# A routed slot gather by an on-chip index, fewer shared tiles ahead of the slots, and a shorter order in linear attention

## The edit

Attention: `gram` first adds two constant products into its banks (a scaled identity, and the constant of the denominator), so the addition on VectorE goes; `sums` is one product with ones that leaves the denominator on every partition; the reciprocal is taken of all 256 columns, and `spread` goes. `mixed` comes ahead of the earlier pair's `mix_turn` and `project`.

Routing: normalized rows go to `xn_dram` by plain DMAs. VectorE compares each row's place with the slot bounds and makes 18 one-hot tiles; 18 products on PE (`select`) give, for each place, which row it holds and its gate. GpSimd gathers each slot's rows from `xn_dram` by that index. The filling and scattering of `slot_dram`, its reads, and the loaded tail of each row go. Six shared down tiles run ahead of the slots, not seven; the spin there goes. `y_dram` holds first and second choices in two halves. Three high parts of the expert weights are made sooner on ScalarE, and their low parts on GpSimd.

```diff
@@ SyncE
-            sp_.wait_ge(slot_out, 2 * TF * 16)
-            for s in range(2):
-                sp_.dma_start(sl_x[:, s, :], slot_dram[s * P:(s + 1) * P, 0:C]).then_inc(sl_ld[s], 16)
-            sp_.dma_start(tail[:, :, :], slot_dram[:, C:ROW].rearrange("(s p) c -> p s c", p=P)).then_inc(ld_tail, 16)
...
+            for i0, i1 in ((0, EARLY), (EARLY, TF - 1)):
+                sp_.wait_ge(n2, i1)
+                for j in range(2):
+                    rows = xn_dram[j * T + i0 * P:j * T + i1 * P, :].rearrange("(i p) c -> p i c", p=P)
+                    sp_.dma_start(rows, xn2[:, i0:i1, :]).then_inc(xn_out, 16)
...
@@ GpSimd
+            pool.wait_ge(n2, TF)
             for e in POOL12:
                 low(w12, w12l, w12h, e, e)
...
-                    pool.indirect_dma_start(
-                        out=slot_dram, out_offset=bass.IndirectOffsetOnAxis(ap=posu[0:n, j, i:i + 1], axis=0),
-                        in_=xn2[0:n, i, :], in_offset=None).then_inc(slot_out, 16)
...
+            def gather(s):
+                if s >= 2:
+                    pool.wait_ge(sl_tx, s - 1)
+                pool.indirect_dma_start(
+                    out=sl_x[:, s % 2, :], out_offset=None, in_=xn_dram,
+                    in_offset=bass.IndirectOffsetOnAxis(ap=idx[:, s:s + 1], axis=0),
+                    bounds_check=2 * T - 1, oob_is_err=False).then_inc(sl_ld[s % 2], 16)
...
+            for s in range(4):
+                gather(s)
             for s in range(SLOTS):
+                if s + 4 < SLOTS:
+                    gather(s + 4)
                 pool.wait_ge(sl_yr, s + 1)
...
@@ VectorE, attention
-                dve.tensor_tensor(mm2[:, j, :], mm2[:, j, :], ident2[:, :, :].rearrange("p k c -> p (k c)"), ALU.add).then_inc(at_m2, 1)
...
+            def inverse(b):
+                j = b % 2
+                dve.wait_ge(at_z, b + 1)
+                dve.reciprocal(zr[:, j, :], ps[:, j, C:2 * C]).then_inc(at_r, 1)
...
@@ VectorE, routing, between the shared steps
+            def pick_rows(k):
+                dve.tensor_scalar(pick[:, k, :], row_no[:, :], row_of[:, k:k + 1], None, ALU.is_equal).then_inc(rt_pick, 1)
...
+            for k in range(4):
+                pick_rows(k)
+            shared_h(KS + 9)
+            for k in range(4, 10):
+                pick_rows(k)
...
@@ TensorE, attention
+                for b in (2 * gp, 2 * gp + 1):
+                    pe.matmul(ps[:, b % 2, 0:C], ident[:, :], diag, start=True, stop=False, skip_group_check=True)
+                    pe.matmul(ps[:, b % 2, C:2 * C], many[:, :], diag, start=False, stop=False, skip_group_check=True)
+                pe.wait_ge(sp_q, SOFT_OF[gp][-1] + 1)
...
-                for v in nxt[0:2]:
+                for v in nxt[0:1]:
                     layer2(v)
                 sums(2 * gp)
                 sums(2 * gp + 1)
-                for v in nxt[2:]:
+                for v in nxt[1:]:
                     layer2(v)
+                mixed(gp)
                 if gp >= 1 and nxt:
                     mix_turn(gp - 1)
-                spread(2 * gp)
-                spread(2 * gp + 1)
-                if gp >= 1 and nxt:
                     project(gp - 1)
-                mixed(gp)
...
@@ TensorE, slots
+            def select(k):
...
+                pe.wait_ge(rt_pick, 2 + k + 1)
+                n = rows_of(k % TF)
+                pe.matmul(ps[:, 4, SUMS:SUMS + 2 * SLOTS], pick[0:n, k, :],
+                          what[0:n, k, :, :].rearrange("p v s -> p (v s)"),
+                          start=(k == 0), stop=(k == 2 * TF - 1), skip_group_check=True).then_inc(rt_sum, 1)
...
-            for i in range(BEFORE_SLOTS):
+            for i in range(BEFORE_SLOTS - 1):
                 shared_down(i)
-            spin(14, 3)
             x_turn(0, 0, 0)
+            shared_down(BEFORE_SLOTS - 1)
```

More of the change, by code:

```diff
@@ L67, in fused_layer @@
     mix_dram = nc.dram_tensor("mix_dram", [B, HEADS * N * HD], F32, kind="Internal").ap()
-    slot_dram = nc.dram_tensor("slot_dram", [SLOTS * P, ROW], F32, kind="Internal").ap()
+    xn_dram = nc.dram_tensor("xn_dram", [2 * T, C], F32, kind="Internal").ap()
     y_dram = nc.dram_tensor("y_dram", [2 * T, C], F32, kind="Internal").ap()
@@ L138, in fused_layer @@
         assert over[0] >= a0 + E * KH * C * 4
-        xn2 = place("xn2", [P, TF, ROW], where=over)
+        at_xn2 = [over[0], over[0] + TF * C * 4]
+        xn2 = place("xn2", [P, TF, C], where=over)
+        pick = nc.alloc_sbuf_tensor_at("pick", [P, 2 * TF, P], F32, offset=at_xn2[0])
+        sl_xTh = place("sl_xTh", [P, 2, C], F32R, where=at_xn2)
+        sl_xTl = place("sl_xTl", [P, 2, C], F32R, where=at_xn2)
+        sl_y = place("sl_y", [P, 2, C], where=at_xn2)
+        sl_s = place("sl_s", [P, 2, H], where=at_xn2)
         m1 = place("m1", [P, TF], where=over)
@@ L151, in fused_layer @@
         base = place("base", [P, E], where=over)
+        what = place("what", [P, 2 * TF, 2, SLOTS], where=over)
         g0 = at[0]
@@ L162, in fused_layer @@
         wTl1 = nc.alloc_sbuf_tensor_at("wTl1", [P, 4, KC, C], F32R, offset=l0)
-        mm2 = place("mm2", [P, 2, C])
-        zs = place("zs", [P, 2, KC])
-        zr = place("zr", [P, 2, KC])
         mm3 = place("mm3", [P, 2, C])
+        zr = place("zr", [P, 2, C])
         og = place("og", [P, 2, C])
@@ L195, in fused_layer @@
         qkb = place("qkb", [P, 2 * C])
+        many = nc.alloc_sbuf_tensor_at("many", [P, P], F32, offset=at[0])
         posb = place("posb", [P, C])
+        cmps = nc.alloc_sbuf_tensor_at("cmps", [P, SLOTS, E], F32, offset=at[0])
         tokb = place("tokb", [P, C])
@@ L201, in fused_layer @@
         assert hs0 + KS * SW * 4 <= w0
[L202 to L206, removed]
+        over = [hs0, hs0 + KS * SW * 4]
         sl_h = place("sl_h", [P, 2, H], where=over)
@@ L209, in fused_layer @@
         sl_hTl = place("sl_hTl", [P, 2, KH * P], F32R, where=over)
-        sl_y = place("sl_y", [P, 2, C], where=over)
         sl_x = place("sl_x", [P, 2, C])
@@ L219, in fused_layer @@
         ident2 = place("ident2", [P, KC, P])
[L220 to L227, removed]
         gb = place("gb", [P, C])
         pb = place("pb", [P, C])
+        after = [at_blocks, at[0]]
+        reach = place("reach", [P, 2 * TF, SLOTS + 1], where=after)
+        inside = place("inside", [P, 2 * TF, SLOTS], where=after)
+        posf = place("posf", [P, 2, TF], where=after)
+        adr = place("adr", [P, TF, E], where=after)
         cb = place("cb", [P, 3, KC])
         eps = place("eps", [P, 1])
-        empty = place("empty", [P, ROW])
         st = place("st", [P, TA, 6])
@@ L240, in fused_layer @@
         slot_no = place("slot_no", [P, SLOTS])
-        tok_no = place("tok_no", [P, TF])
-        tail = place("tail", [P, SLOTS, ROW - C])
-        twice = place("twice", [P, SLOTS])
+        row_y = place("row_y", [P, 2, TF])
+        row_no = place("row_no", [P, P])
+        slot_at = place("slot_at", [P, SLOTS + 1])
+        fetched = place("fetched", [P, SLOTS])
+        odds = place("odds", [P, 2, TF])
+        slot1 = place("slot1", [P, 2 * TF])
+        row_of = place("row_of", [P, 2 * TF])
         gate = place("gate", [P, SLOTS])
         idx = place("idx", [P, SLOTS], U32)
-        posu = place("posu", [P, 2, TF], U32)
+        prd = place("prd", [P, 2, TF, E])
+        upto = place("upto", [P, E])
         esl = place("esl", [P, SLOTS])
@@ L258, in fused_layer @@
         ld_hb = sem("ld_hb")
-        ld_tail = sem("ld_tail")
-        h_out, slot_zero = sem("h_out"), sem("slot_zero")
+        ld_w3 = sem("ld_w3")
+        h_out = sem("h_out")
         mix_out = [sem(f"mix_out{b}") for b in range(B)]
-        slot_out, o_r, o_out = sem("slot_out"), sem("o_r"), sem("o_out")
+        xn_out, o_r, o_out = sem("xn_out"), sem("o_r"), sem("o_out")
         sl_ld = [sem(f"sl_ld{i}") for i in range(2)]
@@ L265, in fused_layer @@
         ld_y = [sem(f"ld_y{i}") for i in range(TF)]
-        k_set, k_ready, k_empty, w3_z = sem("k_set"), sem("k_ready"), sem("k_empty"), sem("w3_z")
+        k_set, k_ready, k_late, w3_z = sem("k_set"), sem("k_ready"), sem("k_late"), sem("w3_z")
+        rt_pick, rt_sum, rt_gate, rt_idx = sem("rt_pick"), sem("rt_sum"), sem("rt_gate"), sem("rt_idx")
         wp_t, wp_c, x_t, x_c, x_ca = sem("wp_t"), sem("wp_c"), sem("x_t"), sem("x_c"), sem("x_ca")
@@ L278, in fused_layer @@
         sp, sp_y, sp_a, sp_e, sp_l, sp_q = (sem(n) for n in ("sp", "sp_y", "sp_a", "sp_e", "sp_l", "sp_q"))
-        at_a, at_m, at_m2, at_z, at_zs, at_r, at_zb, at_m3, at_o, at_g = (
-            sem(n) for n in ("at_a", "at_m", "at_m2", "at_z", "at_zs", "at_r", "at_zb", "at_m3", "at_o", "at_g"))
+        at_c, at_a, at_m, at_z, at_r, at_m3, at_o, at_g = (
+            sem(n) for n in ("at_c", "at_a", "at_m", "at_z", "at_r", "at_m3", "at_o", "at_g"))
         hb_r, xs_t, xs_c, y_p, h2_r, st2, mv2, sd2, rs2_r, n2, n2_t, n2_c, n2_l, r_l, lg_r, lg_z = (
@@ L285, in fused_layer @@
```

(185 more changed lines are left out.)

25 lines of the change are left out of this document (3 added, 22 removed).

## What the kernel has to compute

```python
h = tok(x, Wp, b)                                   # (8, 64, 256)
h = concat([h, txt], axis=1)                        # (8, 141, 256)
# attention, 16 heads of 16, on x = layernorm(h)
q = heads(softplus(gelu(x @ q_w1.T + q_b1) @ q_w2.T + q_b2))
k = heads(softplus(gelu(x @ k_w1.T + k_b1) @ k_w2.T + k_b2))
v = heads(gelu(x @ v_w.T + v_b)); g = gelu(x @ g_w.T + g_b)
z = 1 / (einsum('bhcn,bhc->bhn', q, k.sum(-1)) * SCALE + 256)
A = einsum('bhcn,bhcm->bhnm', q, k)
out = (einsum('bhnm,bhdm->bhdn', A, v) * SCALE + v) * z
h = h + (out * g) @ p_w.T + p_b
# experts: 8, two per row, hidden 352; a shared one of hidden 704; xf = layernorm(h)
top, idx = top_k(xf @ Wg, 2); w = softmax(top) at idx
y = sum_e w[:, e] * ((silu(xf @ W1[e]) * (xf @ W2[e])) @ W3[e])
out = h + y + (silu(xf @ Ws1) * (xf @ Ws2)) @ Ws3
```

## Baseline

| | before |
|---|---|
| median of 3 runs | 311.56 us (311.17 to 316.54) |
| profiled execution | 314.29 us, span 312.5 us |
| PE busy | 275.5 us (88%) |
| DVE / ACT / POOL busy | 163.1 / 129.3 / 81.1 us |
| mean granted PE clock | 0.965 |
| chain, by engine | PE 59%, DMA 10%, DVE 9%, POOL 7% |

### One profiled run, no edit

How to read it: one execution, slowest core, us unless ns; L and a number is a source line. 1 busy time by engine, 2 the same in 40 slices (tenths; PEclk the granted TensorE clock), 3 DMA queues, 4 the chain that set the end, 5 groups by cost and what they waited for, 6 DMA issues and landing times.

```text
span 312.5 us, 5530 instructions
## 1 busy us (share of the span) xinstructions
PE 275.5 (88%) x1785; PEld 252.4 (81%) x1786; DVE 163.1 (52%) x385; ACT 129.3 (41%) x241; POOL 81.1 (26%) x98
## 2 busy tenths in 40 slices
PE   2869899999988977899799999889999999999940
PEld 2768789898877866799699876689999999999820
DVE  0047785666767446953646298344333333443236
ACT  2124465579363106345524491034444444444300
POOL 9603000370002000004702788203222222322210
PEclk9979999999999779999979999999999999999995
DMA  6986219959614545920000312512222222220057
GB/s 184 203 202 221 53 37 340 395 220 318 144 37 64 194 72 98 287 72 0 2 0 15 109 68 86 76 45 73 80 71 66 62 67 62 67 74 14 0 168 276
DMA packets 46263, 36.09 MB, mean 115 GB/s; under 512 B 24707, under 2 KB 41828, under 8 KB 46229
## 3 DMA queue, kind: packets, MB, share of 16 engines
q1 hardware_dynamic: 41900, 24.45, 28.5%
q0 software_dynamic: 3280, 8.78, 8.7%
q10 hardware_dynamic: 1064, 2.62, 2.7%
HBM read 25.02 MB, written 12.42 MB: 120 GB/s over the span
## 4 chain that ended last, share of the span: by engine, by line
PE 59%; DMA 10%; DVE 9%; SPq 7%; POOL 7%; issue 5%; ACT 2%; POOLq 0%; DVEq 0%; ACTq 0%
PE ps L1573 15%; PE ps L1591 9%; PE ps L1485 8%; POOL slot_dram L597 7%; PE ps L1321 7%; SPq L438 4%; PE ps L1330 4%; PE ps L1581 3%; DMA wnat<-in_L_attn_p_w_dram 3%; DMA mix_dram<-ogr 2%; PE ps L1423 2%; PE ps L1286 2%; DVE hb L1207 2%; PE ps L1537 2%; DMA xs<-mix_dram 1%
## 5 line engine op out<-in xcount | busy, mean ns | idle before, releaser
L605 POOL DMA_INDIRECT y_dram<-sl_y,idx x25 | 24.6, 985 | 76.3 <-ACT sl_y L797 76.3
L1573 PE MATMUL ps<-w12h,sl_xTh 128*128 x100 | 34.3, 343 | 0.4 <-DVE sl_xTl L1148 0.4
L1181 DVE TENSOR_TENSOR sl_hTl<-ps,sl_hTh 128x384 fp32r<-128x384 f32 x25 | 14.0, 558 | 37.8 <-ACT sl_hTh L791 37.8
L1573 PE MATMUL ps<-w12l,sl_xTh 128*128 x100 | 32.2, 322 | 0.0
L1573 PE MATMUL ps<-w12h,sl_xTl 128*128 x100 | 32.1, 321 | 0.0
L797 ACT ACTIVATE sl_y<-ps,gate 128x256 f32<-128x256 f32 x25 | 11.8, 474 | 42.1 <-PE ps L1591 42.1
L597 POOL DMA_INDIRECT slot_dram<-xn,posu x18 | 22.4, 1245 | 20.6 <-DVE posu L1136 15.5
L1485 PE MATMUL ps<-x2Th,ws12h 128*128 128x384 f32 (+1 forms) x72 | 25.0, 347 | 2.5 <-DVE hsT L1052 2.3
L1556 PE MATMUL ps<-ws,hsT 128*128 128x256 f32 (+3 forms) x108 | 26.9, 394 | 0.0
L1556 PEld LDWEIGHTS ps<-ws,hsT 128*128 128x128 f32 (+3 forms) x108 | 18.8, 187 | 7.3 <-issue 5.3
L1485 PE MATMUL ps<-x2Th,ws12l 128*128 128x384 f32 (+1 forms) x72 | 24.4, 338 | 0.0
(11 more groups left out here) (235 smaller groups left out, 696.8 us busy)
## 6 DMA issues: line engine op xcount, KB each, us to landing
w<-in_L_ffn_W_dram SPq DMA_DIRECT2D x16, 352.0 KB, 8.2
slot_dram<-empty POOLq DMA_DIRECT2D x1, 3250.0 KB, 13.0
sl_x<-slot_dram SPq DMA_DIRECT2D x25, 128.0 KB, 2.1
w<-in_L_ffn_W_dram SPq DMA_DIRECT2D x8, 256.0 KB, 4.1
ws<-in_L_ffn_Ws_dram SPq DMA_DIRECT2D x2, 704.0 KB, 5.1
hb<-h_dram SPq DMA_DIRECT2D x1, 1024.0 KB
mix_dram<-og SPq DMA_DIRECT2D x8, 128.0 KB
xs<-mix_dram SPq DMA_DIRECT2D x8, 128.0 KB, 2.0
```

The costliest lines, as they stand in the source:

```text
L605: pool.indirect_dma_start(out=y_dram, out_offset=bass.IndirectOffsetOnAxis(ap=idx[:, s:s + 1], axis=0), in_=sl_y[:, s % 2, :], in_offset=N ...
L1181: dve.tensor_tensor(sl_hTl[:, j, :], ps[:, 4 * j + 2, 0:KH * P], sl_hTh[:, j, :], ALU.subtract).then_inc(sl_hl, 1)
L1573: ins = pe.matmul(ps[:, 4 * j + n, 0:H], x[:, j, k * P:(k + 1) * P], w[:, at12], start=(k == 0 and w is w12hf and x is sl_xTh), stop=(k == ...
```

## On the chip

Run time went up by 3.5%.

The changed kernel took 323.25 us (median of 4 runs, 321.7 to 323.93), the kernel before 314.05 us over its 4 runs (311.17 to 316.87): 1.035 times as long, 95% interval 1.029 to 1.042. The forecast was 304.5 us. The profiled execution took 321.7 us, its span was 319.9 us.

What follows compares the result with a forecast made beforehand. The prediction held that order matters more than total work in all three places: attention 5 us gained, ahead of the slots 3 gained, tail 1 lost, together 7 us, giving 304.5 us, range 299.5 to 310.

Steps and rivals of the forecast that it cites:

- This step: Last attention pair: broadcast-sum product and wide reciprocal replace add, sums, small reciprocals and spread; mixing begins near 112.2, about 3 us gained.
- Its constant products run before the wait for q and k: Attention: the new constant products run ahead of the wait for q and k; no time was charged for them.
- the forecast's 5 us: Attention gain: about 3 us from the last pair's earlier mixing, 2 us from mixing ahead of the earlier pair's turn.
- Routing and slots: Ahead of the slots: TensorE done near 197, VectorE's weight remainders near 200; first slot product from 202.88 to about 200, 3 us gained.
- the earlier low parts on GpSimd: Expert weights' low parts made earlier on GpSimd: may gain or cost a microsecond; not in the sum.
- Tail: After the last slot: shared products would end at 303.54, combining begins near 304 instead of 303.05; 1 us lost.
- the postponed tile: Shared down tile moved behind the last slot: adds 2.98 us to TensorE there.
- the forecast's 3 - 1: Terms outside attention: 3 us gained ahead of the slots, 1 us lost in the tail.
- The way to the other side: One-hot work delays shared products, idle PE loses clock, 25 gather waits of 0.4 us: 316 us; slower was given 0.07.

## Afterwards

### Why the prediction was wrong

**The main cause: a reciprocal that was widened from 4 to 256 columns.** The change drops the step that spread the inverse, and so takes the reciprocal of all 256 columns, eight times, where the kernel before took four of 4 columns. The forecast let mixing of the last pair begin 1.9 us after its mask (110.31 to 112.2), instead of 4.9, and took 3 us from that. It gave the reciprocal no price of its own: behind the mask (0.42 us) and the broadcast product (0.4 us) its 1.9 us leave about 1.1 us for the reciprocal and the scaling. This step failed. In the trace the reciprocal took 1.749 us where the scaling behind it, a multiplication of the same width, took 0.424 us; each pair has two of each, so the last pair's scaling ended 5.5 us after its mask. And the forecast priced the last pair alone, while all eight reciprocals were on the chain. With the reciprocal replaced by a multiplication of the same size and nothing else changed, the kernel took 310.39 us instead of 323.25, and 0.9875 of the kernel before instead of 1.035; mixing of the last pair then began 2.2 us after its mask. That is shown, not only argued.

The Trainium skill ("Vector Engine (DVE) Microarchitecture Reference", section 5.2 on measured stream behaviour) states a slope of 1.0417 ns per column and about 75 ns per instruction for built-in one- and two-source operations, measured there on integer streams; an estimate by it is 0.34 us for 256 columns. The multiplication (0.416 us) comes near, the reciprocal (1.749 us) does not, and the measurement decides. The Trainium skill's "VectorE: DVE Perf Modes" (on the fixed hardware budget) says that the reciprocal is an iterated division; that agrees with a slower rate, but no run here looked inside it.

**A second price: PE's clock.** While VectorE worked through the last pair, PE was busy only 1.87 of 4 us; its granted clock then fell to 0.50, that is 1.2 GHz, from 124 to 132 us, and eight projection products took 3.79 us instead of about 2.0. The Trainium skill's "TensorE: Matmul & The Clock Gate" (HAM oscillation) describes the pattern for waits on DMA: behind such a wait the next stretch of products starts cold; here the wait was on VectorE, and the trace agrees. The price is not the reciprocals' alone: the kernel before also lost clock in attention (0.62 from 112 to 116 us). With the multiplication the clock stayed at 1.00 throughout attention. Why it fell at one wait and not at another no run here separates.

**"Its constant products run before the wait for q and k" was right of the order and wrong of the path.** The forecast took them as free. Each pair pays 4 x 0.43 = 1.73 us of PE time, and in three of four pairs q and k were already there, so it stood on the chain (72.16, 98.91 and 113.91 us). Leaving them out brought the first shared product 3.5 us sooner with the multiplication in place (128.80 to 125.27), at full clock in both. With the wide reciprocal in place it came 2.5 us sooner (140.74 to 138.25), but there the half clock fell in other places, so that number holds more than the products.

**Without these prices about the forecast's 5 us remains.** The forecast gave attention 5 us: 3 in the last pair, and 2 because mixing no longer waits behind the earlier pair's turn. With neither the wide reciprocal nor the constant products the first shared product comes at 125.27 us, 5.7 us ahead of the kernel before (130.97). Both replaced pieces leave work out, so 5.7 us bounds what this attention could have given; what the new order alone is worth was not run. It has a price too, which the forecast left out. PE no longer waits for the reload of the mix, but it waits longer for ScalarE's copy, because the projection now stands right behind its turn (PE's waits in attention: us in total, times, longest us; kernel before, then after):

```profile
PE ps L1408 <- DMA xs<-mix_dram: 4.8, 5, 1.2
PE ps L1423 <- ACT xsT L667: 0.7, 1, 0.7
```

```profile
PE ps L1434 <- ACT xsT L669: 4.1, 4, 1.4
```

So the forecast's 5 us for attention failed in two terms: the reciprocal was left without a price, and work moved to PE was taken as hidden.

**Routing and slots: right in the limit, and in the sum partly by luck.** The forecast was 3 us gained ahead of the slots, and VectorE, not TensorE, as the limit there. In the changed kernel the first slot product waits 1.91 us for VectorE and its weight remainders, as foreseen, though the one-hot products took 4.1 us where 2.5 had been estimated as their delay. The way from the first shared product to the first slot product is 66.60 us instead of 71.91, 5.3 us shorter, and only 2.4 of them come where the forecast looked, behind the shared up products. The other 2.9 us come inside the up products, where it gave the earlier low parts on GpSimd a microsecond either way: there one small VectorE operation of the routing took 2.14 us in the kernel before, ending just as GpSimd ended its weight low parts, and the next twelve products took 3.27 us instead of 2.32. In the kernel after GpSimd did these low parts before the routing began (chains, kernel before, then after; that GpSimd held VectorE up is not shown):

```profile
152.35 2.14 DVE eq L1096
...
156.28 3.27 PE ps L1485 x12
```

```profile
162.13 0.24 DVE eq L1092
...
164.17 2.32 PE ps L1493 x12
```

Of these 5.3 us, 2.1 come back before the last slot's down product, all of it in the first slot: behind the wait PE's granted clock was 0.67 from 208 to 212 us, and the first slot's twelve products took 3.66 us instead of about 2.2. The net of 3.2 us agrees with the forecast's 3, but half of what was gained, and all that came back, were not in its terms.

**Tail: right.** One us was to be lost by the postponed tile; the stretch from the last slot's down product to the end grew from 17.7 to 18.5 us. With attention as before and all the rest as changed the kernel took 311.69 us, 0.9895 of the kernel before. From its first shared product to its end it was 2.0 us shorter, the size of the forecast's 3 - 1.

**The way to the other side named the wrong place.** It had one-hot work on VectorE holding up the shared products, a lost clock ahead of the slots and late gathers, and no word of attention. Behind attention the clock was lost once, at the first slot. The gathers did not hold up the slots: the loop from the first slot product to the last down product grew by 2.1 us in all, not by 10.

### What to carry to other kernels

A step that only spreads a small result may be there so that an expensive operation stays small: before removing it, price the operation at the new width by its own rate, not by that of a multiplication, and count how often it stands on the chain. Work moved to an engine "ahead of a wait" is free only where the trace shows that wait; look up, occurrence by occurrence, which side arrives last. When one part of a joint change fails, exchange its single suspect for an operation of the same size and leave the order alone: here that brought the kernel from 3.5% above the kernel before to 1.2% below it.

### What the runs showed of the hardware

- The fp32 reciprocal on VectorE took 178 ns for 4 columns, 216 ns for 9 and 1749 ns for 256: (1749 - 178) / 252 = 6.2 ns per column. On the same 256 columns a multiplication by a constant took 416 ns; a minimum with a constant took 180 ns for 25 columns, so such operations cost about 1.0 ns per column, an estimate from these two. The reciprocal's rate is six times slower, which does not show in a narrow one.
- A gather of 128 rows held GpSimd for 1.04 us and a scatter for 1.02; with both in every slot GpSimd was busy 28.5 of the 50 us from 240 to 290, instead of 13.8, and the slots did not slow down: PE was busy 49.2 of those 50 us, against 49.4.
